# Unread matrix products in the waits of TensorE at the end of an attention and mixture-bias layer

## Chip, cores and metric

The kernel runs on one core of one Trainium2 chip. The metric is the device time of one execution in microseconds (us); lower is better. Times are medians of several executions.

## What is computed

The reference is one transformer layer on 8 sequences ("blocks") of 128 tokens by 512 features. Its first half is cross-attention with 32 query heads in 8 groups, and its second half, which the change is about, is a routed bias layer:

```python
x = x + _L0_xattn_ref(_layernorm(x), ctx_4096, ctx_4096, ...)
x = x + _L0_ffn_ref(_layernorm(x), router_weight, router_bias, expert_bias)

def _L0_ffn_ref(hidden_states, router_weight, router_bias, expert_bias):
    flat = hidden_states.reshape(T, H)
    logits = jnp.einsum('th,eh->te', flat, router_weight) + router_bias
    scores = jax.nn.softmax(logits, axis=-1)
    topk_w, topk_idx = jax.lax.top_k(scores, K_TOP)
    w_sum = topk_w.sum(axis=-1, keepdims=True)
    w_dense = zeros((T, E)).at[arange(T)[:, None], topk_idx].add(topk_w)
    bias_mix = jnp.einsum('te,eh->th', w_dense, expert_bias)
    return flat * w_sum + bias_mix
```

There are 64 experts, of which the 8 with the highest scores are kept for each token.

## The kernel before

The kernel is written engine by engine: each engine has its own list of instructions in an order fixed by hand, and semaphores tie them together. `pe`, `act`, `dve`, `pool` and `sp` stand for TensorE, ScalarE, VectorE, GpSimd and the queue that issues the transfers. The attention goes through 8 groups of heads, and inside a group through the 8 blocks (B = 8, numbered 0 to 7). A product that must keep fp32 accuracy is made of three products of high and low parts (`wo_hi`, `wo_lo`, `oT_hi`, `oT_lo`); they are 128x128 by 128x512 each.

In the last group the feed-forward half of each finished block is threaded between the attention steps of the later blocks. After the last attention step only the feed-forward chains of blocks 5, 6 and 7 (B - 3, B - 2, B - 1) are left, and this stretch is called the tail here. For one block the chain is:

- DVE adds the attention output to the residual (`accumulate`, L1221), takes its mean and variance (`ffn_stats`, L1339 to L1347), and GpSimd the reciprocal root (L684, L686).
- PE transposes the new residual (`ffn_xT`, four transposes, L1677), ScalarE copies the result out of PSUM (L1010), and PE makes the router logits from it (`ffn_logits`, eight 64-column products in the trace, L1684).
- DVE scales and shifts the logits and finds their maximum (`ffn_max`, L1355 to L1365), ScalarE takes the exponentials (L1026).
- DVE keeps the best eight (`ffn_keep`, L1371 to L1388) and leaves them in two halves in `ff_split`.
- PE transposes those (`ffn_kept`, one transpose, L1698), ScalarE copies them out (L1033), and PE multiplies them by the high and the low half of the expert biases (`ffn_mix`, two 512-column products, L1706 and L1707).
- ScalarE scales the residual (L1018), DVE adds the mixture to it (`ffn_out`, L1396), and `sp` stores the block (L475).

DVE works through the tail in this order: `ffn_keep(5)`, `ffn_max(6)`, `accumulate(7)`, `ffn_stats(7)`, `ffn_keep(6)`, `ffn_max(7)`, `ffn_out(5)`, `ffn_keep(7)`, `ffn_out(6)`, `ffn_out(7)` (L1408 to L1417). PE's order is the end of the block `block.tensor`: the output product of block 7, in which `tail` places the transposes and logits of block 6 and the kept transpose of block 5, then `ffn_mix(5)`, `ffn_xT(7)`, `ffn_logits(7)`, `ffn_kept(6)`, `ffn_mix(6)`, `ffn_kept(7)`, `ffn_mix(7)`.

The chains of blocks 0 to 5 have their logits in the PSUM bank `bank_a`, those of blocks 6 and 7 in `score[0]` and `probT`; the mixtures of blocks 6 and 7 are in `score[1]` and `attnT`. `bank_a` is read for the last time when DVE scales the logits of block 5; that instruction raises the semaphore `f_logit` to 6.

Of the kernel before, what the change touches and what calls it, by code (L numbers as in the profile page):

```python
# [27 lines left out]
B, S, E = 8, 128, 512  # L28
# [9 lines left out]
P = 128  # L38
# [40 lines left out]
def xattn_ffn(nc, x, ctx, pos, mask, rope, wq, wk, wv, wo, router, router_bias, expert_bias, out):  # L79
    v_dram = nc.dram_tensor("v_dram", (KV * NH * P, HB * D), F32, kind="Internal").ap()  # L80
    k_dram = nc.dram_tensor("k_dram", (KV * P, T), F32, kind="Internal").ap()
    with ExitStack() as stack:
# [3 lines left out]
        def at(name, cols, dt, offset, parts=P):  # L86
            return nc.alloc_sbuf_tensor_at(name, [parts] + cols, dt, offset=base + int(offset * kib))

        def bank(name):
            return stack.enter_context(nc.psum_tensor(name, [P, W], F32))  # L90

        def sem(name):
            return stack.enter_context(nc.semaphore(name))
# [57 lines left out]
        wo_hi = at("wo_hi", [GH, E], F32R, 144)  # L151
# [38 lines left out]
        bank_a, bank_b = bank("bank_a"), bank("bank_b")  # L190
# [104 lines left out]
        f_logit = sem("f_logit")  # L295
# [21 lines left out]
        def out_bank(b, last):  # L317

            return bank_c if last and b % 2 else outp0
# [1101 lines left out]
        def _(pe):  # L1421
# [79 lines left out]
            for c in range(C):  # L1501
                pe.wait_ge(ctx_hi, c + 1)
                pe.wait_ge(b_hi, c + 1)
                for b in early:
                    pe.matmul(early_bank(U_V + b)[:, :], ctxT_hi[:, c, b * S:(b + 1) * S], wv_hi[0][:, c, :],
                              start=c == 0, stop=False)
                pe.wait_ge(ctx_lo, c + 1)
                for b in early:
                    pe.matmul(early_bank(U_V + b)[:, :], ctxT_lo[:, c, b * S:(b + 1) * S], wv_hi[0][:, c, :],
                              start=False, stop=False)  # L1510
                pe.wait_ge(b_lo, c + 1)
                for b in early:
                    last = pe.matmul(early_bank(U_V + b)[:, :], ctxT_hi[:, c, b * S:(b + 1) * S], wv_lo[0][:, c, :],
                                     start=False, stop=c == C - 1)
# [54 lines left out]
            def output(b, n, first, fresh, g, last, between=None):  # L1569


                ps = out_bank(b, last)
                pe.wait_ge(ot_lo, n + 1)
                if not first:

                    pe.wait_ge(acc_done, n - 1 if last and b else n)
                for h in range(GH):
                    if fresh:
                        pe.wait_ge(b_lo, B_O + h + 1 + g * GH)
                    cols = slice(h * S, (h + 1) * S)  # L1580
                    w = (wo_hi[:, h, :], wo_lo[:, h, :])
                    if between:
                        between(h)
                    pe.matmul(ps[:, :], oT_hi[:, cols], w[0], start=h == 0, stop=False)  # L1584
                    pe.matmul(ps[:, :], oT_hi[:, cols], w[1], start=False, stop=False)  # L1585
                    pe.matmul(ps[:, :], oT_lo[:, cols], w[0], start=False, stop=h == GH - 1).then_inc(o_done, 1)  # L1586
# [78 lines left out]
            def ffn_xT(b):  # L1665

                pe.wait_ge(acc_done, B * (KV - 1) + b + 1)
                if b == 0:
                    pe.wait_ge(proj_free, U_K + Q0 + 5 + (KV - 2) * B)
                elif b < B - 2:  # L1670
                    pe.wait_ge(f_logit, b)
                elif b == B - 2:
                    pe.wait_ge(exp_done, STEPS)
                else:
                    pe.wait_ge(pt_lo, STEPS)
                for c in range(C):
                    last = pe.transpose(logit_bank[b][:, c * P:(c + 1) * P], resid[:, b, c * P:(c + 1) * P], ident[:, :])  # L1677
                last.then_inc(f_xT, 1)

            def ffn_logits(b):  # L1680

                pe.wait_ge(f_xTs, b + 1)
                for c in range(C):
                    last = pe.matmul(logit_bank[b][:, 0:NX], ff_xT[:, c * P:(c + 1) * P], routerT[:, c, :], start=c == 0, stop=c == C - 1)  # L1684
                last.then_inc(f_raw, 1)

            def ffn_kept(b):

                pe.wait_ge(f_klo, b + 1)
                if b == 0:  # L1690
                    pe.wait_ge(f_colsums, 1)
                elif b < B - 2:
                    pe.wait_ge(f_out, b)
                elif b == B - 2:
                    pe.wait_ge(exp_done, STEPS)
                else:
                    pe.wait_ge(ot_lo, STEPS)
                pe.transpose(mixes[b][:, 0:S], ff_split[:, :, :].rearrange("p a k -> p (a k)").bitcast(F32), ident[:, :]).then_inc(f_keptT, 1)  # L1698

            def ffn_mix(b):  # L1700

                pe.wait_ge(f_keptTs, b + 1)
                if b == 0:
                    pe.wait_ge(f_ebhi, 1)
                    pe.wait_ge(f_eblo, 1)
                pe.matmul(mixes[b][:, :], ff_splitT[:, :], ff_eb_hi[:, :], start=True, stop=False)  # L1706
                pe.matmul(mixes[b][:, :], ff_splitT[:, :], ff_eb_lo[:, :], start=False, stop=True).then_inc(f_mix, 1)  # L1707
# [34 lines left out]
            def tail(h):  # L1742
                if h == 1:
                    ffn_xT(B - 2)
                if h == GH - 1:
                    ffn_logits(B - 2)
                    ffn_kept(B - 3)

            output(B - 1, STEPS - 1, False, False, KV - 1, True, tail)
            ffn_mix(B - 3)  # L1750
            ffn_xT(B - 1)
            ffn_logits(B - 1)
            ffn_kept(B - 2)
            ffn_mix(B - 2)
            ffn_kept(B - 1)
            ffn_mix(B - 1)


# [37 lines left out]
```

## Time and profile before

| | us |
|---|---|
| median of 3 runs | 630.6 |
| the three runs | 630.49, 630.60, 632.16 |
| the profiled execution, device time | 630.11 |
| its span, first to last instruction | 628.3 |
| PE busy / DVE busy / ACT busy / POOL busy in the span | 589.3 / 485.2 / 397.9 / 417.2 |
| mean granted clock of TensorE | 0.98 |

The span is 1.8 us shorter than the device time of the same execution. PE is the engine with most busy time over the whole span, but a share over the span says nothing on the last 12 us, where the attention is done. The granted clock is a share of the full 2.4 GHz: 1.00 is 2.4 GHz and 0.50 is 1.2 GHz. Two further columns matter below: in a timeline the brackets behind a row give how long the engine was idle before it and what ended that, and in a table of stretches PEclk gives the granted clock.

### The profile page before, as it was taken

How to read it: one execution, taken by the hardware profiler on the slowest of the kernel's cores; microseconds unless marked ns; L12 is line 12 of the kernel's file. 1: busy time of each engine (PE TensorE's matmuls, PEld its weight loads, DVE VectorE, ACT ScalarE, POOL GpSimd, SP SyncE). 2: the span in 40 equal slices, each digit the busy share in tenths (PEclk: the TensorE clock that was granted, in tenths of full speed). 3: DMA queues.
4: the chain of work that ended last, by engine and by line, in shares of the span. 5: the costliest groups of instructions: out<-in, count | busy, mean ns of one | idle time of the engine just before them, and what ended most of it. 6: DMA issues, size and time to landing. Idle time of an engine off the chain costs nothing.

```text
span 628.3 us, 10559 instructions
## 1 busy us (share of the span) xinstructions
PE 589.3 (94%) x2980; PEld 491.2 (78%) x2980; DVE 485.2 (77%) x796; ACT 397.9 (63%) x1054; POOL 417.2 (66%) x386
## 2 busy tenths in 40 slices
PE   9999979785799999999999999999999999999886
PEld 7878767564588888888888888888888888877674
DVE  5687798475687877987787888779877877877886
ACT  5335554454667777777677677777776766775453
POOL 5475877355587787868877876878688773573221
PEclk9999989799899999999999999999999999999997
DMA  8975134110311121112203101211111020000001
GB/s 287 348 219 153 60 116 145 40 35 1 117 33 36 51 85 51 52 36 64 67 33 100 46 20 50 83 50 50 50 50 67 15 86 18 18 17 1 35 33 69
DMA packets 30817, 45.40 MB, mean 72 GB/s; under 512 B 3008, under 2 KB 11328, under 8 KB 30784
## 3 DMA queue, kind: packets, MB, share of 16 engines
q1 hardware_dynamic: 30256, 43.95, 21.9%
q0 software_dynamic: 384, 1.05, 0.4%
q8 instruction: 15, 0.25, 0.2%
q14 instruction: 18, 0.15, 0.1%
q10 hardware_dynamic: 144, 0.00, 0.0%
HBM read 35.03 MB, written 9.96 MB: 72 GB/s over the span
## 4 chain that ended last, share of the span: by engine, by line
PE 68%; DVE 10%; issue 7%; POOL 6%; ACT 4%; DMA 2%; SPq 2%; DVEq 0%; ACTq 0%; POOLq 0%
PE outp L1584 8%; PE outp L1586 8%; PE outp L1585 8%; PE score L1565 8%; PE bank_a L1438 4%; PE bank_a L1440 4%; PE bank_a L1439 4%; PE probT L1597 4%; POOL rot L486 2%; DMA v_dram<-v_stage 2%; PE attnT L1426 2%; PE attnT L1424 2%; PE attnT L1425 2%; PE bank_c L1440 2%; PE bank_c L1438 2%
## 5 line engine op out<-in xcount | busy, mean ns | idle before, releaser
L486 POOL TENSOR_TENSOR rot<-rot,sinT 128x512 f32<-128x512 f32 x80 | 109.6, 1370 | 63.9 <-ACT rot L725 63.8
L875 ACT ACTIVATE probs<-score,negmax 128x128 f32<-128x128 f32 x256 | 91.1, 369 | 31.6 <-DVE negmax L1208 31.6
L601 POOL TENSOR_TENSOR probs<-probs,rsum 128x512 f32<-128x512 f32 x64 | 69.1, 1080 | 51.2 <-DVE rsum L1214 51.2
L1584 PE MATMUL outp<-wo_hi,oT_hi 128*128 128x512 f32 x240 | 95.5, 398 | 2.1 <-DVE oT_lo L1233 1.3
L1586 PE MATMUL outp<-wo_hi,oT_lo 128*128 128x512 f32 x240 | 93.8, 391 | 0.0
L1585 PE MATMUL outp<-wo_lo,oT_hi 128*128 128x512 f32 x240 | 93.5, 389 | 0.0
L1221 DVE TENSOR_TENSOR resid<-resid,outp 128x512 f32<-128x512 f32 x60 | 41.0, 684 | 53.1 <-PE outp L1586 53.1
L1065 DVE TENSOR_TENSOR qT<-qT,rot 128x512 f32<-128x512 f32 x57 | 69.8, 1224 | 6.1 <-POOL rot L486 3.5
L1565 PEld LDWEIGHTS score<-kT,qT 128*128 128x128 f32 x512 | 66.7, 191 | 5.8 <-issue 1.0
L1565 PE MATMUL score<-kT,qT 128*128 128x128 f32 x512 | 67.5, 275 | 0.6 <-ACT probs L875 0.6
L1438 PE MATMUL bank_a<-x_hi,w_hi 128*128 128x512 f32 x128 | 55.5, 434 | 9.7 <-ACT part_s L748 2.7
L887 ACT ACTIVATE pT_hi<-probT 128x512 fp32r<-128x512 f32 x64 | 38.3, 599 | 40.7 <-PE probT L1597 40.3
L989 ACT ACTIVATE oT_hi<-attnT 128x512 fp32r<-128x512 f32 x64 | 38.3, 598 | 39.7 <-PE attnT L1426 39.6
L1233 DVE TENSOR_TENSOR oT_lo<-attnT,oT_hi 128x512 fp32r<-128x512 f32 x64 | 44.2, 691 | 15.5 <-ACT oT_hi L989 15.5
L1584 PEld LDWEIGHTS outp<-wo_hi,oT_hi 128*128 128x128 f32 x240 | 45.2, 188 | 13.9 <-DVE oT_lo L1233 3.2
L1586 PEld LDWEIGHTS outp<-wo_hi,oT_lo 128*128 128x128 f32 x240 | 45.0, 188 | 10.2
L875 ACT ACTIVATION_READ_ACCUMULATOR probs<-score,negmax 128x1 f32 x256 | 52.8, 206 | 0.0
L1585 PEld LDWEIGHTS outp<-wo_lo,oT_hi 128*128 128x128 f32 x240 | 45.1, 188 | 9.4
L1440 PE MATMUL bank_a<-x_hi,w_lo 128*128 128x512 f32 x128 | 51.0, 398 | 0.0
L1439 PE MATMUL bank_a<-x_lo,w_hi 128*128 128x512 f32 x128 | 50.4, 394 | 0.0
L491 POOL TENSOR_TENSOR wo_lo<-ring_b,wo_hi 128x512 fp32r<-128x512 f32 x28 | 35.2, 1292 | 22.6 <-ACT wo_hi L783 22.6
L1227 DVE TENSOR_TENSOR pT_lo<-probT,pT_hi 128x512 fp32r<-128x512 f32 x64 | 43.6, 681 | 8.0 <-ACT pT_hi L887 8.0
(273 smaller groups left out, 1519.3 us busy)
## 6 DMA issues: line engine op xcount, KB each, us to landing
ring_b<-in_wo SPq DMA_DIRECT2D x32, 256.0 KB, 2.6
ring_a<-in_wq SPq DMA_DIRECT2D x28, 256.0 KB, 2.8
v_dram<-v_stage SPq DMA_DIRECT2D x16, 256.0 KB, 3.9
v_raw<-v_dram SPq DMA_DIRECT2D x16, 256.0 KB, 2.6
k_dram<-k_stage SPq DMA_DIRECT2D x14, 256.0 KB, 2.0
kT<-k_dram SPq DMA_DIRECT2D x14, 256.0 KB, 2.6
ctx_in<-in_ctx SPq DMA_DIRECT2D x8, 256.0 KB, 4.1
ring_b<-in_wv SPq DMA_DIRECT2D x8, 256.0 KB, 7.3
```

Of the source, the lines that this page charges most:

```text
L486: pool.tensor_tensor(rot[:, k0 % 2, :], rot[:, k0 % 2, :], sinT[:, half * W:(half + 1) * W], ALU.mult).then_inc(sin_done, 1)
L601: pool.tensor_tensor(probs[:, p], probs[:, p], rsum[:, p, :].unsqueeze(2).broadcast_to([P, GH, S]), ALU.mult).then_inc(soft_done, 1)
L875: last = act.activation(probs[:, p, h, :], heads(score[p][:, :])[:, h, :], ACT.Exp, bias=negmax[:, p, h:h + 1], accum_out=sums[:, p, h:h + 1])
L1065: dve.tensor_tensor(dst, src, rot[:, k % 2, :], ALU.add).then_inc(rope_done, 1)
L1233: dve.tensor_tensor(oT_lo[:, :], attnT[:, :], oT_hi[:, :].bitcast(F32), ALU.subtract).then_inc(ot_lo, 1)
L1438: pe.matmul(ps[:, :], w[0], m[0], start=start and c == 0, stop=False, skip_group_check=True)
L1439: pe.matmul(ps[:, :], w[0], m[1], start=False, stop=False, skip_group_check=True)
L1440: last = pe.matmul(ps[:, :], w[1], m[0], start=False, stop=stop and c == HALVES - 1, skip_group_check=True)
L1565: last = pe.matmul(score[p][:, h * S:(h + 1) * S], qT[:, half, h, b % HB * S:(b % HB + 1) * S], kT[:, b * S:(b + 1) * S], start=True, stop ...
L1584: pe.matmul(ps[:, :], oT_hi[:, cols], w[0], start=h == 0, stop=False)
L1585: pe.matmul(ps[:, :], oT_hi[:, cols], w[1], start=False, stop=False)
L1586: pe.matmul(ps[:, :], oT_lo[:, cols], w[0], start=False, stop=h == GH - 1).then_inc(o_done, 1)
```

## The change

A helper `keep_busy(n)` issues n products of 128x128 by 128x512 from `wo_hi` into `bank_a`. Each starts and stops its own accumulation, nothing reads them, and none raises a semaphore. Fifteen such products are placed at five places in the tail of PE's list: 3 ahead of the transposes of block 7, 3 ahead of its logits, 2 between the kept transpose of block 6 and its mixture, 5 ahead of the kept transpose of block 7, and 2 ahead of its mixture. In front of the first stands a wait for `f_logit` at 6, after which `bank_a` is free. The lists of the other engines are the same as before.

```diff
+            def keep_busy(n):
+
+                for _ in range(n):
+                    pe.matmul(bank_a[:, :], wo_hi[:, 0, 0:P], wo_hi[:, 1, :], start=True, stop=True)
+
             output(B - 1, STEPS - 1, False, False, KV - 1, True, tail)
             ffn_mix(B - 3)
+            pe.wait_ge(f_logit, B - 2)
+            keep_busy(3)
             ffn_xT(B - 1)
+            keep_busy(3)
             ffn_logits(B - 1)
             ffn_kept(B - 2)
+            keep_busy(2)
             ffn_mix(B - 2)
+            keep_busy(5)
             ffn_kept(B - 1)
+            keep_busy(2)
             ffn_mix(B - 1)
```

## Rows read from the trace of the kernel before

**Rows 1.** The page's slices: granted TensorE clock in 40 equal slices of the span.

```profile
PEclk9999989799899999999999999999999999999997
```

**Rows 2.** Table of stretches: start:end, length, busy us and count per engine, PEclk.

```profile
core 0: us, PE busy (x) PEld busy (x) DVE busy (x) ACT busy (x) POOL busy (x), PEclk, DMA share, GB/s
85.00:88.00 3.00, 0.68 (x4) 0.29 (x3) 2.90 (x4) 1.24 (x3) 1.46 (x1) 1.00 0.12 44
88.00:91.00 3.00, 3.00 (x8) 2.32 (x9) 2.90 (x5) 1.52 (x3) 1.06 (x1) 0.51 0.23 87
593.00:596.00 3.00, 1.61 (x11) 1.16 (x10) 2.77 (x11) 0.35 (x3) 0.69 (x3) 1.00 0.23 87
617.00:620.00 3.00, 2.00 (x14) 1.39 (x12) 2.73 (x12) 1.60 (x4) 0.99 (x3) 1.00 0.03 8
620.50:621.00 0.50, 0.13 (x2) 0.11 (x1) 0.47 (x3) 0.32 (x2) 0.13 (x1) 0.57 0.00 0
623.00:625.00 2.00, 1.53 (x3) 0.52 (x3) 0.44 (x1) 0.98 (x2) 0.23 (x1) 0.50 0.42 158
```

**Rows 3.** The chain that ended last, in the tail: start us, us, what.

```profile
616.92 0.70 DVE resid L1221
617.64 0.70 DVE ff_stats L1339
...
622.56 0.23 DVE ff_split L1388
622.79 0.04 issue
622.84 0.49 PE attnT L1698
```

**Rows 4.** Timeline, the logits of block 6: start us, us, engine, instruction [idle before].

```profile
615.07 1.00 PE L1684 MATMUL score<-routerT,ff_xT 128*128 128x64 f32 x8
616.27 0.28 DVE L1362 SCALAR_TENSOR_TENSOR ff_logit<-score,ff_rstd,ff_shift 128x64 f32<-128x64 f32 x1 [1.05 <-PE score L1684]
```

**Rows 5.** Timeline, mixture of block 5 to logits of block 7.

```profile
616.96 0.40 PE L1707 MATMUL bank_b<-ff_eb_lo,ff_splitT 128*128 128x512 f32 x1
617.66 0.66 PE L1677 MATMUL probT<-ident,resid 128*128 128x128 f32 x4 [0.31 <-DVE resid L1221]
...
619.01 1.10 PE L1684 MATMUL probT<-routerT,ff_xT 128*128 128x64 f32 x8 [0.69 <-ACT ff_xT L1010]
620.20 0.33 PE L1698 MATMUL score<-ident,ff_split 128*128 128x128 f32 x1
620.38 0.28 DVE L1362 SCALAR_TENSOR_TENSOR ff_logit<-probT,ff_rstd,ff_shift 128x64 f32<-128x64 f32 x1
```

**Rows 6.** Timeline, from the mixture of block 6 to the end.

```profile
620.89 0.79 PE L1706 MATMUL score<-ff_eb_hi,ff_splitT 128*128 128x512 f32 x1 [0.37 <-ACT ff_splitT L1033]
...
622.84 0.48 PE L1698 MATMUL attnT<-ident,ff_split 128*128 128x128 f32 x1 [0.72 <-DVE ff_split L1388]
623.35 0.28 ACT L1033 ACTIVATE ff_splitT<-attnT 128x128 fp32r<-128x128 f32 x1 [1.24 <-PE attnT L1698]
623.68 0.79 PE L1706 MATMUL attnT<-ff_eb_hi,ff_splitT 128*128 128x512 f32 x1 [0.37 <-ACT ff_splitT L1033]
624.27 0.63 PE L1707 MATMUL attnT<-ff_eb_lo,ff_splitT 128*128 128x512 f32 x1
625.04 0.75 DVE L1396 SCALAR_TENSOR_TENSOR ff_out<-attnT,ff_rsum,ff_y 128x512 f32<-128x512 f32 x1 [1.59 <-PE attnT L1707]
```

**Rows 7.** Timeline of PE, 512-column products at 1.00, the last two a mixture.

```profile
601.09 0.39 PE L1586 MATMUL bank_c<-wo_hi,oT_lo 128*128 128x512 f32 x1
601.32 0.39 PE L1584 MATMUL bank_c<-wo_hi,oT_hi 128*128 128x512 f32 x1
...
605.04 0.48 PE L1706 MATMUL bank_b<-ff_eb_hi,ff_splitT 128*128 128x512 f32 x1
605.36 0.39 PE L1707 MATMUL bank_b<-ff_eb_lo,ff_splitT 128*128 128x512 f32 x1
```

**Rows 8.** Timeline of PE, 512-column products while the clock is at 0.50.

```profile
88.33 0.63 PE L1425 MATMUL outp<-ctxT_lo,wk_hi 128*128 128x512 f32 x1
88.76 0.63 PE L1426 MATMUL outp<-ctxT_hi,wk_lo 128*128 128x512 f32 x1
```

## The prediction

> **What bounds the kernel now.** I read the granted clock first, because the change only adds work to TensorE and can give something back only through the speed of that engine. The last of the forty slices stands at 0.7, after a long row of nines [rows 1]. The table of stretches places the fall: PEclk is 1.00 up to 620, 0.57 as a mean over 620.5 to 621 and 0.50 from there to the end [rows 2]. So the clock falls to 1.2 GHz at about 620.6 and stays there for the last PE work of the kernel.
>
> Next I read the chain that ended last, to see which of that slow work anyone waits for. From 616.92 on the chain lies on DVE, which goes through its list almost without a hole until it has split the kept scores of block 7 at 622.79. Then it passes to PE [rows 3]. From there the timeline shows one thing at a time: the kept transpose on PE (622.84, 0.48 us), the copy on ScalarE (623.35), the two mixture products on PE (623.68 to 624.27 + 0.63 = 624.90), the last addition on DVE at 625.04 [rows 6], and the store. Only three PE instructions on this path are slow because of the clock.
>
> **What the clock costs today.** The same kept transpose for block 6 took 0.33 us at 1.00 [rows 5], against 0.48 [rows 6]: 0.15. A mixture took from 605.04 to 605.36 + 0.39 = 605.75, 0.71 us, at 1.00 [rows 7], against 623.68 to 624.90, 1.22 us, now [rows 6]: 0.51. Together 0.66. The mixture of block 6, slow too, starts at 620.89 [rows 6] and costs nothing: DVE takes its result only after it has kept the scores of block 7, and that ends at 622.79 [rows 3]. If the mixture also ran with its second weights loaded ahead, its two starts could come 0.23 apart, like 601.09 and 601.32 [rows 7], and not 0.32; so the most there is to gain here is 0.66 + 0.09 = 0.75 us, and the least, with no fall of the clock prevented, 0.
>
> **What the fifteen products cost.** One in a train takes 0.23 us from its start to the next start at full clock [rows 7], and 0.43 at half clock [rows 8]. In PE's order every real instruction behind them has to wait until they have gone through. Place by place, at full clock:
>
> - *Wait for the semaphore.* It asks for the scaled logits of block 5, long before, since those of block 6 are scaled at 616.27 [rows 4]. Nothing.
> - *Three ahead of the transposes of block 7.* The last mixture product of block 5 starts at 616.96, so the three start at 617.19, 617.42 and 617.65, and the transposes can start at 617.88, not 617.66 [rows 5]. This is the one place without cover: 0.22 late. Copy and logits follow, so the logits end at about 620.33, not 619.01 + 1.10 = 620.11. How much of it reaches DVE is read from the hand-over for block 6: its logits ended at 616.07 and DVE started at 616.27, 0.20 later [rows 4]. So today block 7's logits are ready for DVE at 620.31, and DVE comes to them at 620.38 [rows 5]: a slack of 0.07. At most 0.15 is left over. The 0.66 us of the four transposes begin with a weight load that the third product would hide, so some of the 0.22 comes back. I take 0.10, with ends 0 and 0.15.
> - *Three ahead of the logits.* PE idles 0.69 us there today [rows 5]; 3 x 0.23 = 0.69, and the copy that ends the wait has moved by the same 0.2. I take nothing; the upper end is 0.1.
> - *Two between kept transpose and mixture of block 6.* From about 620.30, they are done at 620.85 or so; the mixture starts at 620.89 today and about 0.1 later then. Nothing.
> - *Five ahead of the kept transpose of block 7.* With the mixture of block 6 at 620.99 and its products 0.32 and 0.23 long, they run from 621.54 to 621.54 + 5 x 0.23 = 622.69. DVE hands over at 622.84 + 0.10. Covered by 0.25; without that cover they would hold the very path that ends the kernel.
> - *Two ahead of the last mixture.* The transpose starts at 622.94, the products about 0.08 behind it take 0.32 + 0.23 and end at 623.57. The copy is there at 622.94 + 0.33 + 0.03 + 0.28 + 0.05 = 623.63 (gaps as between 622.84, 623.35 and 623.68 [rows 6]). Covered, by only 0.06.
>
> **The sum.** -0.66 for the clock and +0.10 for the late transposes: -0.56 us. The profiled execution, 628.3 of span and 630.11 in all, would become 629.55; it lies 0.5 under the median of the three runs, 630.6, so on the median the forecast is 630.0. That is 0.09%, and a measurement of this kernel can tell about 0.3% (1.9 us) from no change. I forecast a small gain that will read as no change.
>
> **Will the clock hold?** The rows show what PE did ahead of two falls. From 85 to 88 it was busy for 0.68 us of 3, and from 88 to 91 the clock stood at 0.51; from 617 to 620 it was busy for 2.00 of 3, with transposes, 64-column products and waits of 0.31 and 0.69 us [rows 5], and the clock fell at 620.6. From 593 to 596, inside the attention, it was busy for 1.61 and the clock stayed at 1.00 [rows 2]. So busy time alone does not settle it. After the change each wait of the tail holds products of the kind that the attention is made of, and by the times above no idle stretch is longer than 0.3 us; that is more work than in any of these three stretches. I expect 1.00 to the end.
>
> The Trainium skill, "TensorE: Matmul & The Clock Gate", section "HAM oscillation — how this bites in real kernels", says that it is long gaps between bursts of matmuls that drop the clock. By that rule the tail, whose longest gap before the fall was 0.69 us [rows 5], would keep its full clock anyway and the products would buy nothing: 630.6. Here the trace disagrees, since the clock fell in the tail [rows 2].
>
> **Rival 1: nothing to win in most executions.** The clock need not fall at the same moment in each execution. Where it falls at 623.6 or later, only the mixture or nothing is slow, and where it holds, 0.10 is paid for nothing. Against it: in the one execution that I see it fell 2.2 us ahead of the last path. Time: 630.6 to 630.7.
>
> **Rival 2: the clock falls all the same, and the products then stand in the way: slower.** If PE is at 0.50 from 620.6, the two products behind the kept transpose of block 6 end at about 621.24, its mixture at 621.24 + 2 x 0.43 = 622.10, and the five products at 622.10 + 5 x 0.43 = 624.25, when the kept transpose of block 7 could have started at 622.84: 1.41 late. The last two push the mixture by another 0.1. That makes +1.5: 631.6 for the profiled execution, 632.1 on the median, 0.24%. It decides from the point where the five end after 622.84, and so as soon as the clock falls before them. For it speaks that 2.00 us of busy time in 617 to 620 did not hold the clock; against it, that 1.61 us inside the attention did [rows 2].
> The same page of the Trainium skill, section "A second HAM failure mode: psum-queue depth-cycling", says that frequent short idling of the engine between groups of matmuls makes its clock swing between the levels. By that the small gaps that remain would let it fall again and give this rival's 632.1. The trace bears it out little: 593 to 596 leaves 1.39 us of 3 without a matmul, and the clock is 1.00 [rows 2].
>
> **How the numbers follow.** Forecast (the clock holds and most of the 0.66 comes back) 0.75; rival 1 0.13; rival 2 0.10; something I do not see 0.02. None of the three leaves the 0.3%: faster needs 1.9 us, and on the last path there is at most 0.75 to win; slower needs more than rival 2's 1.5. With the spread of single runs (630.49 to 632.16) I put 0.02 on faster, 0.94 on same and 0.04 on slower. Low end: the lowest time shown, 630.11, less 0.75 is 629.4, taken as 629.3. High end: 631.6, rival 2 reckoned from the profiled execution; the same rival reckoned from the median, 632.1, is left out, and so about 1 in 10 in all.
>
> **What would show it.** Right: PEclk 1.00 until PE's last product; last kept transpose 0.33 us and last mixture 0.7 us; the transposes of block 7 some 0.2 later after the third product; DVE without a wait before the last addition other than that for the mixture; a span near 627.7. Wrong: PEclk at 0.50 before 623, with the kept transpose of block 7 directly behind a product and not behind DVE; or a wait on DVE for the logits of block 7 of more than 0.2 us.

## The result, and the profile after

The changed kernel takes 629.41 us (median of 20 runs, 628.64 to 630.71) against 630.62 for the kernel before (20 runs, 628.96 to 632.16). The ratio is 0.9983, 95% interval 0.9975 to 0.9990: by it 1.07 us less, between 0.63 and 1.58 (the two medians themselves are 1.21 apart). The forecast was 630.0 in a range of 629.3 to 631.6, and "no change" at the bound of 0.3%; both hold, but the gain is about twice the 0.56 of the sum, and its interval does not reach zero. The profiled execution after took 629.03 us with a span of 627.2, against 630.11 and 628.3.

The same stretches as in [rows 2], after:

```profile
core 0: us, PE busy (x) PEld busy (x) DVE busy (x) ACT busy (x) POOL busy (x), PEclk, DMA share, GB/s
85.00:88.00 3.00, 0.70 (x4) 0.61 (x4) 2.90 (x4) 0.67 (x2) 1.03 (x1) 1.00 0.00 0
88.00:91.00 3.00, 3.00 (x15) 2.49 (x14) 2.90 (x4) 2.10 (x4) 1.65 (x1) 1.00 0.28 106
...
617.00:620.00 3.00, 3.00 (x20) 2.33 (x19) 2.61 (x14) 1.05 (x2) 1.43 (x5) 1.00 0.01 3
620.50:621.00 0.50, 0.50 (x3) 0.41 (x4) 0.50 (x1) 0.50 (x3) 0.00 (x0) 1.00 0.00 0
623.00:625.00 2.00, 0.81 (x3) 0.30 (x2) 0.75 (x1) 0.73 (x2) 0.00 (x0) 1.00 0.37 135
```

The three stretches of the tail now stand at 1.00, where they had 1.00, 0.57 and 0.50 [rows 2]. The second line is as important: here the clock is 1.00 from 88 to 91, where the profile of before had 0.51, and the change touches nothing there. So the moments at which the clock falls differ between executions.

The timeline of the tail after, PE with the rows of DVE and ScalarE that it waits for or that wait for it (start us, us, engine, instruction, idle before):

```profile
616.39 0.69 DVE L1221 TENSOR_TENSOR resid<-resid,bank_c 128x512 f32<-128x512 f32 x1
616.42 0.39 PE L1707 MATMUL bank_b<-ff_eb_lo,ff_splitT 128*128 128x512 f32 x1
...
616.65 0.85 PE L1752 MATMUL bank_a<-wo_hi 128*128 128x512 f32 x3
...
617.33 0.60 PE L1677 MATMUL probT<-ident,resid 128*128 128x128 f32 x4
...
617.69 0.95 PE L1752 MATMUL bank_a<-wo_hi 128*128 128x512 f32 x3
...
618.62 1.10 PE L1684 MATMUL probT<-routerT,ff_xT 128*128 128x64 f32 x8
...
619.75 0.71 PE L1752 MATMUL bank_a<-wo_hi 128*128 128x512 f32 x2
...
619.93 0.28 DVE L1362 SCALAR_TENSOR_TENSOR ff_logit<-probT,ff_rstd,ff_shift 128x64 f32<-128x64 f32 x1
...
620.93 1.31 PE L1752 MATMUL bank_a<-wo_hi 128*128 128x512 f32 x5
...
622.38 0.33 PE L1698 MATMUL attnT<-ident,ff_split 128*128 128x128 f32 x1
...
622.47 0.71 PE L1752 MATMUL bank_a<-wo_hi 128*128 128x512 f32 x2
...
622.75 0.28 ACT L1033 ACTIVATE ff_splitT<-attnT 128x128 fp32r<-128x128 f32 x1 [1.10 <-PE attnT L1698]
...
623.08 0.50 PE L1706 MATMUL attnT<-ff_eb_hi,ff_splitT 128*128 128x512 f32 x1
623.41 0.40 PE L1707 MATMUL attnT<-ff_eb_lo,ff_splitT 128*128 128x512 f32 x1
623.95 0.75 DVE L1396 SCALAR_TENSOR_TENSOR ff_out<-attnT,ff_rsum,ff_y 128x512 f32<-128x512 f32 x1 [0.96 <-PE attnT L1707]
```

L1752 are the unread products. To be free of what happened earlier, I measure the tail from the start of the last residual addition (L1221) to the end of the last mixture addition (L1396). Before it is 616.92 to 625.79 [rows 3, 6], 8.87 us; after it is 616.39 to 624.70, 8.31 us. The difference is 0.56, the sum of the prediction: the last kept transpose starts 0.07 later in the tail (5.99 us into it and not 5.92), and the path from there to the last addition is 0.63 shorter. The other 0.53 between the two profiles was there before the tail began (616.92 against 616.39).

### The profile page after: what moved, and what is told of

The parts are those of the page before. It is cut to its first block, busy times and chain, and to the rows that moved or that the text cites. A ratio compares the mean times of both kernels' runs of the same rounds, so it can differ in the third digit from the quotient of the medians.

```text
span 627.2 us, 10589 instructions
## 1 busy us (share of the span) xinstructions
PE 589.6 (94%) x2995; PEld 491.7 (78%) x2995; DVE 485.5 (77%) x796; ACT 396.7 (63%) x1054; POOL 417.5 (67%) x386
## 4 chain that ended last, share of the span: by engine, by line
PE 73%; DVE 10%; POOL 6%; issue 6%; ACT 4%; DMA 0%; DVEq 0%; ACTq 0%; POOLq 0%
PE outp L1584 8%; PE outp L1586 8%; PE outp L1585 8%; PE score L1565 8%; PE bank_a L1438 4%; PE bank_a L1440 4%; PE bank_a L1439 4%; PE probT L1597 4%; POOL rot L486 2%; PE attnT L1426 2%; PE attnT L1425 2%; PE attnT L1424 2%; PE bank_c L1440 2%; PE bank_c L1439 2%; PE bank_c L1438 2%
## 5 line engine op out<-in xcount | busy, mean ns | idle before, releaser
L1221 DVE TENSOR_TENSOR resid<-resid,outp 128x512 f32<-128x512 f32 x60 | 41.0, 684 | 53.2 <-PE outp L1586 53.2
```

## The experiments

The theory, called theory A in the expectations below, is that the products keep TensorE's clock at 2.4 GHz over the last path and cost nothing while a wait covers them. Its rivals are that something else moves the medians, that fewer products would do, and that the products hold up real work. Every kernel below ran with the kernel before on the same chip. "Tail" is the stretch just defined, in the one profiled execution of each. The comparisons were made on several chips ("wait alone" to "first six" on one, "ten" to the second early wait on another, the next three on a third, the last row on a fourth), so between these groups I compare ratios, and medians only within a group.

| kernel | median us | ratio to before, 95% interval | tail us |
|---|---|---|---|
| before (profile) | | | 8.87 |
| the change, first time | 629.41 | 0.9983, 0.9975 to 0.9990 | 8.31 |
| wait alone | 630.75 | 1.0007, 0.9994 to 1.0019 | 8.86 |
| the change again | 629.78 | 0.9992, 0.9982 to 1.0001 | 8.32 |
| last nine alone | 629.38 | 0.9991, 0.9979 to 1.0002 | 9.34 |
| first six alone | 630.07 | 0.9994, 0.9985 to 1.0004 | 8.68 |
| ten in place of five | 630.42 | 0.9998, 0.9986 to 1.0010 | 9.07 |
| without the first three | 629.89 | 0.9990, 0.9980 to 1.0001 | 8.22 |
| 8 + 8 early, fifteen in the tail | 629.09 | 0.9967, 0.9954 to 0.9980 | 8.33 |
| 8 in the second early wait, fifteen in the tail | 628.30 | 0.9962, 0.9949 to 0.9974 | 8.33 |
| 8 + 16 early, twelve in the tail | 627.98 | 0.9964, 0.9951 to 0.9977 | 8.23 |
| 8 + 16 early, none in the tail | 628.94 | 0.9975, 0.9965 to 0.9984 | 8.86 |
| 8 + 16 + 28 early, twelve in the tail | 629.73 | 0.9992, 0.9980 to 1.0003 | 8.23 |
| 8 + 16 + 12 early, twelve in the tail | 628.30 | 0.9967, 0.9956 to 0.9979 | 8.22 |

**The wait alone.** All products out, the wait stays:

```diff
             pe.wait_ge(f_logit, B - 2)
-            keep_busy(3)
             ffn_xT(B - 1)
-            keep_busy(3)
...
-            keep_busy(2)
             ffn_mix(B - 1)
```

> Theory A: the whole gain of the change (1.07 us on the medians, interval of the ratio 0.9975 to 0.9990; in the two profiles the tail from the last residual addition to the last addition of a mixture shrank from 8.87 to 8.31 us, by 0.56) is TensorE's clock in the tail. With the wait for f_logit alone and none of the fifteen products the ratio to the kernel before is 1.000 within its interval, and the granted clock falls to 0.50 somewhere in the tail again, at a moment that need not be 620.6; the tail is then between 8.2 us (no fall) and 9.6 us (a fall during the logits of block 7, so that these are slow too: 0.84 us more at most, of which 0.07 is slack). Rival B: something else than the products moves the medians (drift of the machine, code placement), and this kernel also reads 0.998.

Two stretches of its tail, and the two DVE rows that bound it:

```profile
620.00:621.00 1.00, 0.93 (x8) 0.75 (x7) 0.93 (x7) 0.00 (x0) 0.72 (x4) 1.00 0.03 8
621.50:625.00 3.50, 2.40 (x5) 1.18 (x5) 2.49 (x11) 2.12 (x5) 0.69 (x3) 0.50 0.23 86
```

```profile
617.54 0.69 DVE L1221 TENSOR_TENSOR resid<-resid,bank_c 128x512 f32<-128x512 f32 x1
...
625.65 0.75 DVE L1396 SCALAR_TENSOR_TENSOR ff_out<-attnT,ff_rsum,ff_y 128x512 f32<-128x512 f32 x1 [1.59 <-PE attnT L1707]
```

The ratio is 1.0007 with 1 inside its interval, the clock falls in the tail again, and the tail is 8.86. So it is the products and not the wait. The fall came near the same point of the tail as before, 3.6 us into it; the longer tail that I allowed for, with slow logits, was not seen.

**The change again,** the kernel unchanged.

> The changed kernel again. Theory A: faster than the kernel before by 0.5 to 1.1 us (ratio 0.9982 to 0.9992), the clock 1.00 until the last product and the tail again 8.3 us within 0.05, because nothing in it then depends on the moment at which the clock would fall. Rival B (chance of the first measurement): a ratio of 0.9997 or more.

Ratio 0.9992, tail 8.32, clock 1.00 to the last product: the tail repeats to 0.01 us. The gain by the ratio is 0.50 us this time, with zero just inside the interval.

**The last nine alone.**

```diff
             pe.wait_ge(f_logit, B - 2)
-            keep_busy(3)
             ffn_xT(B - 1)
-            keep_busy(3)
             ffn_logits(B - 1)
```

> Only the products of the last three places (2, 5 and 2), none ahead of the transposes and the logits of block 7. Theory A with the price of rival 2: what the first six do is to keep the clock past 620.6. Without them it can fall ahead of the five, which then take 0.43 us each and end after DVE has handed over: the last kept transpose starts up to 1.4 us late, directly behind a product, and the tail is up to 9.7 us in such a profile; in executions where the clock holds it is 8.2 us (no late transposes: 0.1 less than the change). Median between the change and 1.0 us above it. Rival C: the last nine alone hold the clock, tail 8.2 us, 0.1 us faster than the change.

Its profile shows rival 2 of the prediction. First the table of stretches of the tail (columns as above):

```profile
620.50:621.00 0.50, 0.50 (x3) 0.20 (x2) 0.44 (x3) 0.28 (x1) 0.27 (x2) 0.66 0.00 0
621.00:624.00 3.00, 3.00 (x8) 2.38 (x8) 2.52 (x11) 1.14 (x3) 0.69 (x3) 0.50 0.25 93
624.50:625.50 1.00, 1.00 (x4) 0.30 (x2) 0.00 (x0) 0.94 (x2) 0.00 (x0) 1.00 0.66 248
```

Then PE's timeline around the five products of the same profile:

```profile
622.08 2.24 PE L1752 MATMUL bank_a<-wo_hi 128*128 128x512 f32 x5
624.15 0.27 PE L1698 MATMUL attnT<-ident,ff_split 128*128 128x128 f32 x1
624.18 0.71 PE L1752 MATMUL bank_a<-wo_hi 128*128 128x512 f32 x2
```

The clock falls before the five products, they take 2.24 us in place of 1.31, and the last kept transpose stands directly behind them, 7.08 us into the tail and not 6.01. The clock is back for the last mixture, and the tail is still 9.34, 1.02 longer than with the change and 0.47 longer than with no products. The median does not follow my expectation: 629.38, not above the change. The twelve runs lie in two groups, eight at 628.65 to 629.45 and four at 630.87 to 631.61, and the profiled one, 630.87, is in the upper. The eight have mean granted clocks of 0.984 to 0.988 and the four of 0.980 to 0.984, which would fit a clock that held in the eight. But no profile of one of the eight shows it, and the runs of the change itself lie in two such groups (twelve at 628.64 to 629.44, eight at 629.92 to 630.71) with no such difference in the mean clock. So how often the clock holds without the first six stays open.

**The first six alone.**

```diff
             ffn_kept(B - 2)
-            keep_busy(2)
             ffn_mix(B - 2)
-            keep_busy(5)
             ffn_kept(B - 1)
-            keep_busy(2)
             ffn_mix(B - 1)
```

> Only the six products of the first two places. Theory A: the clock is held past the point 3.7 us into the tail at which it fell in the kernel before, but the waits behind it are empty again, so it can fall later, and then the last mixture alone is slow (0.51 us): tail 8.3 us without a fall, 8.8 to 8.97 with one; median 0 to 0.6 us above the change. Rival C: six are enough and the other nine do nothing: tail 8.3 us and the same median as the change.

The table of stretches of this kernel's tail:

```profile
620.00:623.50 3.50, 1.83 (x9) 0.98 (x8) 3.24 (x16) 1.42 (x4) 1.32 (x6) 1.00 0.20 75
624.00:625.00 1.00, 0.99 (x2) 0.27 (x2) 0.00 (x0) 0.55 (x1) 0.00 (x0) 0.54 0.31 119
```

And the last mixture in its PE timeline:

```profile
623.90 0.66 PE L1706 MATMUL attnT<-ff_eb_hi,ff_splitT 128*128 128x512 f32 x1 [0.37 <-ACT ff_splitT L1033]
624.36 0.63 PE L1707 MATMUL attnT<-ff_eb_lo,ff_splitT 128*128 128x512 f32 x1
```

As theory A has it: the six carry the clock past the point at which it fell before, and it falls during the last mixture, which ends at 624.99, 1.09 us after its start; with the change it takes 0.73. The tail is 0.36 longer than the change's, and the median 0.3. In these two profiles neither group was enough by itself: without the first the clock was lost ahead of the kept transpose, without the last at the mixture.

**Ten in place of five.**

```diff
             ffn_mix(B - 2)
-            keep_busy(5)
+            keep_busy(10)
             ffn_kept(B - 1)
```

> Ten unread products in place of five ahead of the kept transpose of block 7, all else as in the change. By the prediction's step on that place the five end about 0.25 us ahead of DVE; in the profiles of the change TensorE then idles 0.15 us as the matmul rows count it (the last product's record ends at 5.85 us into the tail, the transpose starts at 6.01). Theory A (a product costs nothing while a wait covers it, and 0.23 us each from there on): 5 x 0.23 = 1.15, less the cover of 0.15 to 0.35, so the last kept transpose starts 0.8 to 1.0 us later and the tail is 9.1 to 9.3 us; median 0.8 to 1.0 us above the change. Rival: the waits have more room than the rows show, or a product whose weights do not change is cheaper than 0.23: tail under 8.8 us.

PE's timeline at the ten products:

```profile
622.29 2.44 PE L1752 MATMUL bank_a<-wo_hi 128*128 128x512 f32 x10
624.57 0.27 PE L1698 MATMUL attnT<-ident,ff_split 128*128 128x128 f32 x1
```

The transpose starts 6.82 us into the tail, 0.81 later, and the tail is 9.07, 0.75 longer than the 8.32 of the change; the ratio is 0.9998, where the change run again had 0.9992 (0.4 us), within the intervals of both. Five products more are 1.15 us, so the cover of the five was 1.15 - 0.81 = 0.34 us, at the upper end of what I expected. The price per product holds, and the tail lands just under my bracket. With ten the gain of the clock is gone.

**Without the first three.** Only the line `keep_busy(3)` ahead of `ffn_xT(B - 1)` is out.

> The change without the three products ahead of the transposes of block 7. Theory A: those three are the one place without cover; without them the transposes start 0.2 us earlier and DVE reaches the scaled logits of block 7 at 3.46 us into the tail and not at 3.54, so the tail is 8.2 us where the clock holds, 0.1 less than the change; the clock may still fall in some executions. Median within 0.3 us of the change. Rival: the first three are what holds the clock: PEclk 0.50 at 3.7 us into the tail again, the five on the path, and a tail over 9 us.

Theory A: the clock holds to the last product, DVE reaches the logits of block 7 at 3.46 us into the tail and not at 3.54, and the tail is 8.22, 0.10 less than the change. The ratios cannot tell the two apart. This bears out the 0.10 of the prediction's second step, and it shows that twelve of the fifteen held the clock.

**Two early waits.** If this is the mechanism, it should work in other places. In the profile after, TensorE waits 2.1 us at 110 and 2.5 us at 117 for ScalarE, and the clock is 0.50 behind each; the chain that ended last lies on PE from 117.3 to 123.3. The first PE row behind each wait, and the stretches that follow:

```profile
110.18 0.47 PE L1438 MATMUL bank_a<-x_hi,w_hi 128*128 128x512 f32 x1 [2.10 <-ACT part_s L748]
...
117.26 0.47 PE L1438 MATMUL bank_a<-x_hi,w_hi 128*128 128x512 f32 x1 [2.51 <-ACT part_t L754]
```

```profile
111.00:114.00 3.00, 3.00 (x8) 2.30 (x7) 0.77 (x2) 0.08 (x1) 0.63 (x1) 0.50 0.46 175
118.00:121.00 3.00, 3.00 (x9) 2.35 (x8) 2.20 (x2) 1.12 (x2) 1.59 (x2) 0.50 0.00 0
```

```diff
+            def early_busy(n):
+                for _ in range(n):
+                    pe.matmul(score[0][:, :], x_hi[:, B11, 0, 0:P], x_hi[:, B11, 0, :], start=True, stop=True)
...
+            early_busy(8)
             m6(0, 0)
             pe.wait_ge(proj_free, U_K + KK)
             m5(0, 0)
+            early_busy(8)
             m7(0, 0)
```

> The change, and eight more unread products (operands x_hi, target score[0]) in each of two waits near the start, ahead of the sixth and the seventh product of the first pair of heads, where TensorE idles 2.1 and 2.5 us (at 110 and 117 us) and the clock stood at 0.50 from 110.9 to 114.3 and from 117.8 to 121.2 in the profile of the change. The chain that ended last runs over PE from 117.3 to 123.3, so there the clock is on the path: twelve products at 0.43 and not 0.23 are 1.6 us. Theory A (the same mechanism works wherever a wait precedes PE work on the path): 0.5 to 1.6 us faster than the change, the clock 1.00 over 117 to 122. Rival D: what is won there is given back, since GpSimd's and DVE's chains behind it (130 to 165 us) end last anyway: less than 0.3 us, though the clock holds.

> As the kernel before this one, with the second of the two early waits filled alone. Theory A: the clock over 117 to 122 is decided by the second wait; the same gain as with both, within 0.3 us. Rival: the first wait is needed too, and the clock still falls at 111 and at 117.

The second of these has only the second `early_busy(8)`. Both are faster than the change beside the kernel before (0.9967 and 0.9962), and 0.8 and 1.6 us faster than the kernel without the first three, run on the same chip: inside theory A's range. But theory A also had the clock at 1.00 over 117 to 122, and in the profile of the first, eight and eight, it is at 0.61 over 118 to 121 (the profiled execution, 630.14, is the slowest of its seven). Its table of stretches:

```profile
111.00:114.00 3.00, 3.00 (x14) 2.45 (x14) 1.40 (x3) 0.66 (x2) 1.27 (x1) 1.00 0.31 105
114.00:117.00 3.00, 1.58 (x7) 0.96 (x6) 0.69 (x1) 0.63 (x1) 0.00 (x0) 1.00 0.20 75
118.00:121.00 3.00, 2.61 (x7) 2.06 (x8) 1.83 (x2) 0.77 (x2) 2.73 (x2) 0.61 0.00 0
```

With the clock held at the first wait, PE came to the second earlier, the eight products were done at 115.6, and 2.8 us of the wait stayed empty. I had sized them by the wait as it was with a slow clock ahead of it. The empty rest does not decide it alone, though. With the second wait alone filled, 2.59 us of it stayed empty and the clock held:

```profile
118.00:121.00 3.00, 2.76 (x12) 2.32 (x13) 1.81 (x2) 1.72 (x4) 2.60 (x2) 1.00 0.00 0
```

Nor was the first wait needed there: the clock was 1.00 over 111 to 114 with nothing in that wait. Over all profiles of this document the products in the second wait are what goes with the clock behind it: over 118 to 121 it stands at 0.50 to 0.63 in the eight profiles without them, and at 1.00 in five of the six with them.

**The waits filled: 8 and 16 early, twelve in the tail; and the same with no product in the tail.** The early part of both, put upon "without the first three" for one and "the wait alone" for the other (`early_busy` now takes the bank as well):

```diff
+            early_busy(8, score[0])
             m6(0, 0)
             pe.wait_ge(proj_free, U_K + KK)
             m5(0, 0)
+            early_busy(16, score[0])
             m7(0, 0)
```

> Twelve unread products in the tail (without the three that have no cover), 8 in the first and 16 in the second early wait. In the kernel with 8 in each, 2.8 us of the second wait stayed empty (115.6 to 118.4) and the clock fell at 118.2 all the same; 16 fill 3.7 of its 4.7 us. Theory A: the clock is 1.00 from 108 to 123 in every execution; the twelve slow products at 0.43 us that lay on the chain are gone, so about 1.6 us less than the kernel without the first three (0.9990 of the kernel before), ratio 0.9960 to 0.9975. Rival D: later waits give it back: ratio 0.998 or more.

> The two early waits filled (8 and 16) and none of the products in the tail. If the two parts add, this is the kernel with both less the gain of the tail: 0.5 to 0.7 us above the kernel with two waits and the tail filled, ratio 0.9970 to 0.9985; the tail itself is 8.8 to 8.9 us where the clock falls in it as before. Rival: the early part moves the moments at which the clock falls and the tail holds its clock by itself (tail 8.2 us).

The first reaches 627.98 us, ratio 0.9964. Its table of the same stretches, to compare with those of eight and eight:

```profile
111.00:114.00 3.00, 3.00 (x15) 2.46 (x14) 1.07 (x2) 0.34 (x1) 0.93 (x1) 1.00 0.42 151
114.00:117.00 3.00, 3.00 (x14) 2.22 (x12) 0.70 (x2) 1.28 (x3) 0.00 (x0) 1.00 0.08 29
118.00:121.00 3.00, 3.00 (x14) 2.44 (x13) 2.14 (x2) 1.22 (x3) 2.07 (x2) 1.00 0.00 0
```

The pair also gives the cleanest measure of the tail, since its two profiles enter it within 0.01 us of each other. The DVE rows that bound it, from the timeline of the kernel with twelve products in the tail:

```profile
615.29 0.69 DVE L1221 TENSOR_TENSOR resid<-resid,bank_c 128x512 f32<-128x512 f32 x1
...
622.77 0.75 DVE L1396 SCALAR_TENSOR_TENSOR ff_out<-attnT,ff_rsum,ff_y 128x512 f32<-128x512 f32 x1 [0.96 <-PE attnT L1707]
```

The same two rows of the kernel with none:

```profile
615.30 0.69 DVE L1221 TENSOR_TENSOR resid<-resid,bank_c 128x512 f32<-128x512 f32 x1
...
623.41 0.75 DVE L1396 SCALAR_TENSOR_TENSOR ff_out<-attnT,ff_rsum,ff_y 128x512 f32<-128x512 f32 x1 [1.59 <-PE attnT L1707]
```

8.23 against 8.86, 0.63 us; the spans are 626.1 and 626.7. The ratios differ by 0.0011, 0.7 us. The two parts add. In the profile with none the clock fell only 4.8 us into the tail, so that the mixture of block 6 still ran at 1.00, and the tail is as long as with the earlier fall of before: only the last path counts, as the prediction had it.

**A third wait.** On top, 28 products in the wait of 8.5 us ahead of the first attention product, and then 12:

```diff
+                if first and b == 0:
+                    early_busy(28, attnT)
                 pe.wait_ge(pt_lo, n + 1)
```

> As the kernel before this one, and 28 unread products into attnT in the wait of 8.5 us ahead of the first attention product (151 to 159 us), behind which the clock stood at 0.50 until 163. Behind that stretch TensorE waits another 2.2 us for DVE (hold) in most profiles, so by the chain it is not on the path there. Theory A with the chain: the clock is 1.00 until 165 and the time stays within 0.4 us of the kernel with two waits filled. Rival: the slow stretch did hold what DVE and ScalarE wait for: 0.5 us or more faster.

> As the kernel with three waits filled, with 12 and not 28 unread products into attnT in the wait of 8.5 us. Filling it with 28 gave 629.73 us (628.00 to 631.63) against 627.98 (627.89 to 629.08) without; its executions with a mean clock of 0.996 and more took 628.0 to 628.8, those at 0.991 to 0.994 took 629.1 to 631.6. Theory E: where the clock falls ahead of or among the 28, they take 28 x 0.43 = 12 us and not 6.4, more than the wait of 8.5 has, and hold the attention product behind them by up to 3.5 us; 12 products take 2.8 or 5.2 us and always fit: the time comes back to within 0.5 us of the kernel with two waits filled, ratio 0.9955 to 0.9972, in a narrow spread. Rival F: it is not their length but that there is any dense work of TensorE in that wait (or that they write attnT) which costs: ratio 0.998 or more and the wide spread again.

With 28 the time is 629.73, 1.75 above the kernel with two waits filled, which neither expectation had. The profile shown is one of its fastest executions (628.43): the 28 take 6.51 us from 149.87 at 1.00 and leave 2.3 us of the wait, and behind it the clock falls all the same (0.61 over 158 to 161), where 1.00 was expected. The twelve runs spread from 628.00 to 631.63, and the three with a mean clock of 0.996 or 0.997 are the three fastest. With 12 the time is back at 628.30 (627.34 to 628.63), ratio 0.9967. That is what theory E says, products that become longer than their wait when the clock is low; but no profile caught a slow execution of the 28, so the cause is argued from the spread and the count, not seen. Filling this wait at all gains nothing that can be measured, as the chain said.

## Why the prediction was right, and where it was off

- *The clock decides, on three instructions of the last path.* Right. The kept transpose went from 0.48 to 0.33 and the mixture from 1.22 to 0.73 (0.71 was forecast), so 0.64 came back and not 0.66; with the wait alone both stay slow.
- *The uncovered first place costs 0.10.* Right: 0.08 at DVE's logits against before (3.54 and 3.46 us into the tail), and 0.10 in the tail when the three are taken out.
- *The other twelve cost nothing.* Right at full clock; the cover of the five is 0.34 us and not 0.25.
- *The sum of -0.56.* Right in the tail, 8.87 to 8.31, and 0.63 without the first three. That it agrees to the last digit is luck: the path came out at -0.63 and the late transposes at +0.07, two errors of 0.03 that cancel (against -0.66 and +0.10). The term that is off is its carrying over to the medians, where 1.07 was measured first (at least 0.63) and 0.50 the second time (an interval that holds 0.56), so that the excess itself is not firmly shown. The sum took one execution before as typical of all. What it left out is that the clock also falls at other places, at different moments in each execution: the median of the kernel before itself moved between 629.92 and 630.69 in the later comparisons, on four chips, as much as the excess. Falls elsewhere may account for the 0.5 us above the sum, but no run isolates them, and the spread of runs may be enough; it stays open whether some executions before have a costlier fall in the tail.
- *Rival 1 and rival 2.* Rival 1, little to win in most executions, is not supported: all three profiles without products in the tail show the fall and a tail of 8.86 or 8.87; three executions cannot say how often it is otherwise. Rival 2 did not happen to the change but is real: with the last nine alone the kept transpose came 1.16 us later than before (7.08 and 5.92 us into the tail), where the prediction had 1.41. It had taken the clock as low to the end; it came back for the last mixture, so the tail was 0.47 longer than before and not 1.5.

The prediction set two rules of the Trainium skill, "TensorE: Matmul & The Clock Gate", against the trace. The first, in "HAM oscillation — how this bites in real kernels", blames long gaps. It fits the wait of 8.5 us: with 12 products at its head PE is idle from 153 to 157 with PEclk 1.00 and then at 0.52 over 158 to 161. It does not fit the tail, where the clock fell in these three profiles with no wait above 0.7 us before it. The second, "A second HAM failure mode: psum-queue depth-cycling", blames frequent short idling, and of the two it is the one that fits the tail of before, with its waits of 0.31 and 0.69 us and PE busy for 2.00 of 3 us. It does not fit 593 to 596 in the attention, busy for 1.61 of 3 at 1.00 [rows 2], and the short gaps that are left after the change did not let the clock fall in either of its two profiles. What tells these stretches apart is not shown by any run here.

## What to carry to other kernels

Where PE's last work follows a chain of small operations on other engines, read the granted clock of that stretch apart from the mean: 0.98 over this kernel hid 0.50 on its last path. Unread products in such waits are free only up to the room of the wait, so size them with the wait as it is at full clock. Then reckon what they take at half clock: where the clock fell ahead of them, in the profile of the last nine alone, they cost more than the fall itself (a tail of 9.34 us against 8.87). Look at all waits ahead of PE work on the chain that ended last and not only at the end: here the two at 110 and 117 us were worth more (0.9975 alone) than the twelve products in the tail on top of them (a further 0.0011), and the kernel with both, 627.98 us, is 0.36% below the one before.

## What was not expected of the hardware

The moment at which the clock falls is not the same from execution to execution of one kernel, and neither is the list of places: in the profile of before it was 0.51 over 88 to 91, in that of the change 1.00, and the two profiles of the change have 0.83 and 0.50 over 161 to 164. In the wait of 8.5 us the clock stayed 1.00 through 4 us without a matmul (153 to 157, behind 12 products), while in the tail it fell with PE busy for 2.00 of 3 us. The two stretches at that wait, with the 12 products:

```profile
153.00:157.00 4.00, 0.00 (x0) 0.00 (x0) 0.00 (x0) 0.73 (x2) 4.00 (x6) 1.00 0.00 0
158.00:161.00 3.00, 2.21 (x5) 1.82 (x6) 2.85 (x4) 0.02 (x1) 2.47 (x2) 0.52 0.78 251
```

The 12 products are not the whole reason, as the kernel before, with none there, shows:

```profile
153.00:157.00 4.00, 0.00 (x0) 0.00 (x0) 0.00 (x0) 0.00 (x0) 4.00 (x5) 0.92 0.00 0
```

Its last matmul had ended at 151.12, and the clock fell only at about 156.4.
